# The exponential of dt from PSUM, its bounds in two instructions, and the first decays copied aside in a selective-scan kernel

## The chip, the core and the metric

The program runs on one core of a Trainium2 chip. The metric is the device time of one launch in microseconds, as the median of several runs. The engines of the core have their own instruction queues and meet only through semaphores: TensorE (PE; its weight loads are the row PEld), VectorE (DVE), ScalarE (ACT), GpSimd (POOL), and SyncE (SP), which issues the transfers.

## What is computed

The reference is a Mamba-like layer followed by a small feed-forward layer, both on `x` of shape 2 x 2048 x 256. The part that the change touches is the selective scan over 512 channels with 16 states each:

```python
delta = jax.nn.softplus(x_conv @ dt_proj_w.T + dt_proj_b)
delta = jnp.clip(delta, 0.0001, 10.0)
...
dA = jnp.exp(jnp.clip(dt[..., None] * A, -10.0, 0.0))
dBx = dt[..., None] * bt[:, None, :] * xt[..., None]
h = dA * h + dBx
hn = jnp.clip(jnp.linalg.norm(h, axis=-1, keepdims=True), 1e-06, None)
scale = jnp.where(hn > 10.0, 10.0 / hn, jnp.ones_like(hn))
h = jnp.where(t % 16 == 15, h * scale, h)
y = jnp.einsum('bn,ben->be', ct, h) + D_param * xt
```

So every 16 steps the state is rescaled by its norm, and the next 16 steps depend on that. The softplus is log(1 + exp(.)), and it is bounded to 0.0001..10.

## The kernel before

The program has two stages, one after the other. The first, `mamba_scan_phase`, does everything up to the scan's output; the second, `gate_ffn_phase`, does the gate, the output projection, the norms and the feed-forward layer. The change touches only the first.

**Tiles and chunks.** The 2048 time steps are cut into 16 tiles (i = 0 to 15) of T = 128 steps, for both batches at once, and a tile into 8 chunks (c = 0 to 7) of CH = 16 steps. Channels lie on the 128 partitions, in EG = 4 groups. The array `decay[par]` (two of them, for even and odd tiles) holds for a tile, per batch and chunk, 64 groups (channel group times state) of 16 steps. It first holds the factors dA, then the scan writes the states h over them, and GpSimd multiplies them in place by C (`weigh`).

**Three tiles at once.** `pipeline` calls `body(i, par)` on each engine. In tile i's body the scan of tile i runs, dt, the decays, B and C are made for tile i+1 (called f2 in the code), the input projection, the convolution and silu for tile i+2 (f1), the first norm for tile i+3, and the sum over states of tile i-1 (`gather_y`). Bodies -3 to 2 and 13 to 16 are written out, 3 to 12 are a hardware loop of two bodies per turn. The order of the work on each engine is written by hand, chunk by chunk, and is what the code says.

**A chunk on VectorE** (the recurrence): `bound` (L797) scales the last state of the chunk before; L888 multiplies it by the chunk's first decay (`inj`); L891 adds that to the first element of `dbx` in PSUM; L892 writes zero over the first decays of this chunk, 128 elements per partition, so that the scan starts afresh there; two scans (L901), one per batch, 1024 elements each; L907 sums the squares. After the scans stands the work for other tiles: `middle(c)` ahead of L907 and `rest(c)` behind it. ScalarE makes the squares behind each scan (L472, `squares`) and, behind L907, the scale in two steps (L476, L478, `norm_scale`), and `bound` of the next chunk waits for that.

**dt of tile i+1 before the change.** `dt_proj(e)` on TensorE writes 256 columns into `p_a` or `p_b` (L575), in turn. VectorE takes them out with bias and an upper bound (L773, `move_dt`), ScalarE computes exp and log (L429, L431, `softplus`), VectorE bounds the result (L778, `bound_dt`). Each is 4 instructions per tile, one per channel group. `dt_proj(2)` and `dt_proj(3)` wait until `move_dt` has emptied their bank. In the chunks: TensorE has groups 0 and 1 in c=0 and groups 2 and 3 in c=2, with six matmuls of `gather_y` between them; VectorE has `move_dt` 0, 1 in c=0 and 2, 3 in c=2, `bound_dt` 0, 1 in c=1 and 2, 3 in c=3.

**Decays of tile i+1.** ScalarE makes them with 64 exponentials (L463), in 12 parts whose limits are in `PART`, from c=2 on; after each part VectorE puts a lower bound on it (L804, `clip`).

**TensorE per chunk.** `make_dbx(s)` (L562) computes the input term of one batch of one chunk into PSUM. It waits until the scan that read this half of `dbx` is done: the one for batch 0 of the next chunk stands at the end of the chunk's work, the one for batch 1 at the start of the next chunk's. Between them, in the order of the code, stand dt_proj, gather_y (L626), turn_xn (L604), bc_proj (L582, L585), in_proj (L614) and turn_u (L596). L891 of a chunk waits for both halves.

Of the kernel before, what the change touches and what calls it, by code (L numbers as in the profile page):

```python
# [12 lines left out]
P = 128  # L13
T = 128
CH = 16
# [6 lines left out]
LOW = -43.0  # L22

# [7 lines left out]
def mamba_scan_phase(nc, x, xn1_d, xnt_d, y_d, xc_d, c_d, w, arenas, ident, buf):  # L31
# [23 lines left out]
    PART = (0, 5, 10, 16, 22, 27, 29, 32, 42, 48, 54, 60, 64)  # L55
# [6 lines left out]
    with ExitStack() as ctx:  # L62
# [55 lines left out]
        inj = sb("inj", [P, B, ST])  # L118

# [26 lines left out]
        s_zero = sem("s_zero")  # L146
# [209 lines left out]
        def _(act):  # L356
# [10 lines left out]
            def body(i, par):  # L367
# [84 lines left out]
                def decays(k, half):  # L452

                    if half == 0 and PART[k] % N == 0:
                        e = PART[k] // N
                        act.wait_ge(s_dt, EG * f2 + e + 1)

                        if inside(i, -1):
                            act.wait_ge(s_y_ps, EG * (i - 1) + e + 1)
# [6 lines left out]
                    if half:  # L466
                        ins.then_inc(s_decay, 1)

# [28 lines left out]
                for c in range(NCH):  # L497
                    if inside(i, 0):
                        squares(B * c)
                    new_decays(B * c)  # L500
                    if inside(i, 0):
                        squares(B * c + 1)
                        norm_scale(c)
                    if c == 0 and now:
                        softplus(0)
                        softplus(1)
# [10 lines left out]
                    if c == 2 and now:  # L517
                        softplus(2)
                        softplus(3)
                    if c == 3 and now:  # L520
                        move_bc()
# [23 lines left out]
        def _(pe):  # L545
# [4 lines left out]
            def body(i, par):  # L550
# [16 lines left out]
                def dt_proj(e):  # L567
# [4 lines left out]
                    elif e >= 2:  # L572
                        pe.wait_ge(s_dtin, EG * f2 + e - 1)
# [33 lines left out]
                def in_proj(half):  # L607
                    if half == 0:
                        pe.wait_ge(s_xnt, DT2 * (f1 + 1))
                    if inside(i, 1):  # L610
                        pe.wait_ge(s_dtin, EG * f2 + 3 + half)
# [43 lines left out]
                for c in range(NCH):  # L655
# [13 lines left out]
                    if c == 2:  # L669
                        if now:  # L670
                            dt_proj(2)
                        if old:
                            gather_y(1, 0, 6)
                        if now:
                            dt_proj(3)
# [28 lines left out]
        def _(dve):  # L704
# [12 lines left out]
            def body(i, par):  # L717
# [62 lines left out]
                def make_u():  # L780

                    dve.wait_ge(s_dt, EG * (f2 + 1))
# [47 lines left out]
                def middle(c):  # L830
                    if later and c == 6:
                        aggregate()
                    if now:
                        if c == 0:
                            move_dt(0)
                        elif c == 1:
# [4 lines left out]
                def rest(c):  # L841
                    if now:
                        if c == 0:
                            move_dt(1)
                        if c == 1:
                            bound_dt(1)
                        if c == 2:
                            move_dt(2)
                            move_dt(3)
                            clip(f2, 1 - par, 0)  # L850
                        if c == 3:
                            bound_dt(2)
                            bound_dt(3)
# [16 lines left out]
                for c in range(NCH):  # L870
# [4 lines left out]
                    first = isinstance(k, int) and k == 0  # L875
                    last = isinstance(i, int) and i == NT and c == 0
                    if (inside(i, 0) and not first) or last:
# [555 lines left out]
```

## Time and profile before

| what | value |
|---|---|
| median of 3 runs | 1572.66 us (1571.82 to 1574.42) |
| profiled execution, its own time | 1572.6 us |
| its span, first to last instruction | 1570.7 us |
| first scan starts at | 87.52 us |
| scan of tile 7 starts, scan of tile 8 starts | 627.34 us, 704.23 us |
| second stage | from about 1297 us to the end |
| granted TensorE clock, mean | 0.853 of full |

The span is 1.9 us shorter than the time of the same execution. The table's tile period of 76.89 us is one of two that alternate in the loop: the starts of the scans of tiles 1 to 12 lie 76.5 to 77.6 us apart. In the timeline a row may stand for several instructions of one kind in a row; its second number is then the time from the first one's start to the last one's end. The bracket at the end of a row is how long the engine was idle just before, and what it waited for. The granted clock of TensorE is either 1.2 or 2.4 GHz; 0.5 and 1.0 in the profile's columns.

### The profile page before, as it was taken

What the parts mean: (1) busy time and instruction counts of PE and PEld (TensorE: products, weight loads), DVE (VectorE), ACT (ScalarE), POOL (GpSimd) and SP (SyncE); (2) the same over time, 40 slices, a digit from 0 to 9 for tenths busy, and PEclk for the clock granted to TensorE, in tenths of its full rate; (3) what the DMA queues carried; (4) which work ended last, traced back from release to release, by engine and by line L of the source; (5) the groups of instructions that cost most, each with busy time, mean ns of one, the idle gap of its engine ahead of it and who ended that gap; (6) DMA issues with size and microseconds to landing.
All of it is one profiled execution on the core that took longest, in us unless ns stands there. A gap on an engine that the chain in (4) does not pass through costs nothing. (4 is left out here: it accounts for less than half of the span.)

```text
span 1570.7 us, 19994 instructions
## 1 busy us (share of the span) xinstructions
PE 1182.8 (75%) x5440; PEld 968.9 (62%) x5440; DVE 1325.0 (84%) x2124; ACT 975.9 (62%) x2452; POOL 746.6 (48%) x427
## 2 busy tenths in 40 slices
PE   2463969596959595959595969595968696799986
PEld 1342757474748484848484848474747585677775
DVE  2589898998989898989989989899998865788885
ACT  3866665757575766666666666666656313777774
POOL 0036556564647474747474747464656651111110
PEclk8765889887979697979796969797979798999998
DMA  2233232313131314141314141414140453344410
GB/s 78 54 89 60 71 77 67 80 63 82 62 82 61 95 47 95 47 95 47 101 42 103 40 112 31 115 27 115 21 109 17 106 174 117 129 156 153 151 51 27
DMA packets 80225, 127.55 MB, mean 81 GB/s; under 512 B 22160, under 2 KB 44304, under 8 KB 80144
## 3 DMA queue, kind: packets, MB, share of 16 engines
q1 hardware_dynamic: 80144, 126.67, 29.8%
q8 instruction: 26, 0.43, 0.1%
q14 instruction: 55, 0.45, 0.1%
HBM read 71.04 MB, written 29.62 MB: 64 GB/s over the span
## 5 line engine op out<-in xcount | busy, mean ns | idle before, releaser
L313 POOL TENSOR_TENSOR sb_decay<-sb_decay,sb_c_ring 128x1024 f32<-128x1024 f32 x254 | 593.0, 2356 | 515.2 <-DVE sb_inj L888 515.2
L901 DVE TENSOR_TENSOR_SCAN sb_decay<-sb_decay,dbx 128x1024 f32<-128x1024 f32 x256 | 571.5, 2274 | 14.2 <-issue 0.4
L626 PE MATMUL p_y<-sb_decay,sb_ident 128*128 128x256 f32 x1920 | 454.6, 395 | 10.8 <-ACT sb_yo L445 10.8
L463 ACT ACTIVATE sb_decay<-sb_dt,sb_a_neg 128x256 f32<-128x256 f32 x1024 | 426.7, 495 | 0.0
L626 PEld LDWEIGHTS p_y<-sb_decay,sb_ident 128*128 128x128 f32 x1920 | 374.7, 198 | 70.9 <-ACT sb_yo L445 13.7
L562 PE MATMUL dbx<-sb_bd,sb_stack 48*128 48x256 f32 x1024 | 190.5, 321 | 227.2 <-DVE sb_decay L901 215.7
L562 PEld LDWEIGHTS dbx<-sb_bd,sb_stack 48*128 48x128 f32 x1024 | 148.2, 206 | 275.3 <-DVE sb_decay L901 241.5
L472 ACT ACTIVATE sb_sq<-sb_decay 128x64 f32<-128x64 f32 x256 | 78.4, 306 | 348.3 <-DVE sb_decay L901 347.8
L804 DVE TENSOR_SCALAR sb_decay<-sb_decay 128x1280 f32<-128x1280 f32 (+1 forms) x192 | 170.3, 887 | 22.1 <-ACT sb_decay L463 22.1
L575 PE MATMUL p_a<-sb_xconv,sb_w_dt 128*128 128x256 f32 x256 | 92.7, 525 | 70.9 <-DVE sb_xconv L765 70.9
L575 PEld LDWEIGHTS p_a<-sb_xconv,sb_w_dt 128*128 128x128 f32 x256 | 64.5, 264 | 89.3 <-DVE sb_xconv L765 39.6
L753 DVE SCALAR_TENSOR_TENSOR sb_xconv<-sb_xin,sb_conv_w_sb,sb_xconv 128x256 f32<-128x256 f32 x192 | 78.7, 478 | 11.8 <-ACT sb_xconv L411 11.8
L476 ACT ACTIVATE sb_lg<-sb_n,sb_consts 128x8 f32<-128x8 f32 x128 | 38.5, 301 | 64.0 <-DVE sb_n L907 64.0
L322 POOL TENSOR_TENSOR sb_bd<-sb_mask,sb_stack 128x512 fp32r<-128x512 f32 x64 | 68.1, 1064 | 20.7 <-DMA sb_stack<-sb_stage_lo 20.7
L1089 POOL TENSOR_TENSOR sb_decay<-sb_decay 128x512 f32<-128x512 f32 x16 | 20.3, 1268 | 109.4 <-DVE sb_xr L1318 109.4
L575 PE MATMUL p_b<-sb_xconv,sb_w_dt 128*128 128x256 f32 x256 | 68.1, 414 | 0.0
L1188 PE MATMUL p_z<-sb_decay 128*128 128x256 f32 x256 | 59.7, 387 | 5.4 <-PEq L62 3.7
L907 DVE TENSOR_REDUCE sb_n<-sb_sq 128x8 f32<-128x128 f32 x128 | 36.3, 284 | 31.5 <-ACT sb_sq L472 29.2
L575 PEld LDWEIGHTS p_b<-sb_xconv,sb_w_dt 128*128 128x128 f32 x256 | 56.0, 219 | 10.5
L891 DVE TENSOR_TENSOR dbx<-dbx,sb_inj 128x128 f32<-128x128 f32 x127 | 38.1, 300 | 28.6 <-PE dbx L562 17.4
L797 DVE SCALAR_TENSOR_TENSOR sb_decay<-sb_scale,sb_decay 128x128 f32<-128x128 f32 x128 | 49.8, 389 | 14.0 <-ACT sb_scale L478 14.0
L1198 PE MATMUL p_o<-sb_decay,sb_ygT 128*128 128x256 f32 x256 | 58.8, 383 | 1.0 <-DVE sb_ygT L1280 1.0
(126 smaller groups left out, 1631.9 us busy)
## 6 DMA issues: line engine op xcount, KB each, us to landing
sb_c_ring<-c_d SPq DMA_DIRECT2D x128, 256.0 KB, 4.2
sb_stack<-sb_stage_hi SPq DMA_DIRECT2D x128, 66.0 KB, 2.4
sb_stack<-sb_stage_lo SPq DMA_DIRECT2D x128, 66.0 KB, 2.4
xc_d<-sb_xconv SPq DMA_DIRECT2D x16, 512.0 KB, 2.6
sb_stack<-sb_stage_hi SPq DMA_DIRECT2D x128, 64.0 KB, 2.3
y_d<-sb_yo SPq DMA_DIRECT2D x16, 512.0 KB, 3.0
sb_decay<-xc_d SPq DMA_DIRECT2D x16, 512.0 KB, 3.7
sb_decay<-y_d SPq DMA_DIRECT2D x16, 512.0 KB, 4.6
```

Of the source, the lines that this page charges most:

```text
L313: pl.tensor_tensor(h, h, cc, ALU.mult).then_inc(s_p, 1)
L322: pl.tensor_tensor(bd[:, k % 2, :, :, :].rearrange("p b n t -> p (b n) t"), m, v, ALU.mult).then_inc(s_bd, 1)
L463: ins = sc.activation(decay[1 - par][:, :, :, m * CH:(m + 1) * CH], dt[:, e, :].rearrange("p (b c t) -> p b c t", b=B, t=CH), ACT.Exp, sca ...
L472: sc.activation(sq[:, b, :], decay[par][:, b, c, CH - 1::CH], ACT.Square, scale=1.0 / NORM_MAX).then_inc(s_sq, 1)
L562: ins = te.matmul(dbx[:, b, e * N * CH:(e + 1) * N * CH], stack[rows, c // 2, b * E + e * P:b * E + (e + 1) * P], bd[rows, (c // 2) % 2, b ...
L575: ins = te.matmul(p_ab[e % 2][:, 0:256], w_dt[:, k, e * P:(e + 1) * P], xconv[:, k, :], start=(k == 0), stop=(k == EG - 1))
L626: ins = te.matmul(p_y[:, 0:B * T], ident[:, :], decay[1 - par][:, :, :, m * CH:(m + 1) * CH], start=(n == 0), stop=(n == N - 1))
L753: v.scalar_tensor_tensor(out=out, in0=src, scalar=conv_w[:, e, tap:tap + 1], in1=out, op0=ALU.mult, op1=ALU.add).then_inc(s_conv, 1)
L804: v.tensor_scalar(a, a, EXP_M10, None, ALU.max).then_inc(s_clip, 1)
L901: v.tensor_tensor_scan(hh, hh, dbx[:, b, :], 0.0, ALU.mult, ALU.add).then_inc(s_scan, 1)
L1188: ins = te.matmul(p_z[:, e * W:(e + 1) * W], w_z[:, c, e * P:(e + 1) * P], xnt[u % 3][:, c, :], start=(c == 0), stop=(c == DT2 - 1))
L1198: ins = te.matmul(p_o[:, b * D:(b + 1) * D], ygT[u % 2][:, e, b * T:(b + 1) * T], w_out[:, e, :], start=(e == 0), stop=(e == EG - 1))
```

## The change

ScalarE takes the exponential straight from PSUM, with the bias in the instruction (`exp_dt`), two groups in c=0 and two in c=2, ahead of the second `squares` of these chunks. VectorE's `move_dt` is gone. `bound_dt` now stands between exp and log, bounds exp(dt) to expm1(1e-4)..expm1(10), and takes two groups in one instruction, in c=0 (middle) and c=2 (rest). The log (`log_dt`) also takes two groups at once, in c=0 and c=3. `dt_proj(3)` now follows `dt_proj(2)` directly. Both, and `in_proj`, wait for `s_sp` (the exp) in place of `s_dtin` (VectorE).

For the first decays, ScalarE copies those of chunks 1 to 7 into a new array `first` at the start of a tile (`keep_first`, two instructions of 448 elements per partition, before its squares), and VectorE then writes zeros over all seven at once in c=0, behind L907. L892 remains only for c=0. The product `inj` reads `first` for c of 1 to 7. The second limit in `PART` goes from 5 to 3, so that the first part of the decays has 3 exponentials and the second 7.

```diff
-    PART = (0, 5, 10, 16, 22, 27, 29, 32, 42, 48, 54, 60, 64)
+    PART = (0, 3, 10, 16, 22, 27, 29, 32, 42, 48, 54, 60, 64)
...
-                def softplus(e):
-                    act.wait_ge(s_dtin, EG * f2 + e + 1)
-                    sc.activation(dt[:, e, :], dt[:, e, :], ACT.Exp).then_inc(s_sp, 1)
-                    act.wait_ge(s_sp, 2 * (EG * f2 + e) + 1)
-                    sc.activation(dt[:, e, :], dt[:, e, :], ACT.Ln, bias=one).then_inc(s_sp, 1)
+                def exp_dt(half):
+                    if half == 0:
+                        need(act, s_u, f2)
+                    for e in (2 * half, 2 * half + 1):
+                        act.wait_ge(s_dt_ps, EG * f2 + e + 1)
+                        sc.activation(dt[:, e, :], p_ab[e % 2][:, 0:256], ACT.Exp, bias=dt_b[:, e:e + 1]).then_inc(s_sp, 1)
+
+                def log_dt(half):
+                    act.wait_ge(s_dtin, 2 * f2 + half + 1)
+                    sc.activation(dt[:, 2 * half:2 * half + 2, :], dt[:, 2 * half:2 * half + 2, :], ACT.Ln, bias=one).then_inc(s_dt, 1)
...
+                def keep_first():
+
+                    act.wait_ge(s_clip, PARTS * (i + 1))
+                    need(act, s_r, NCH * i)
+                    for b in range(B):
+                        sc.activation(first[:, b, :, :], decay[par][:, b, 1:NCH, 0::CH], ACT.Copy).then_inc(s_first, 1)
...
                     elif e >= 2:
-                        pe.wait_ge(s_dtin, EG * f2 + e - 1)
+                        pe.wait_ge(s_sp, EG * f2 + e - 1)
...
-                def move_dt(e):
-                    if inside(i, 0) and e == 0:
-                        dve.wait_ge(s_decay, PARTS * f2)
-                    dve.wait_ge(s_dt_ps, EG * f2 + e + 1)
-
-                    v.tensor_scalar(dt[:, e, :], p_ab[e % 2][:, 0:256], dt_b[:, e:e + 1], -LOW,
-                                    ALU.add, ALU.min).then_inc(s_dtin, 1)
-
-                def bound_dt(e):
-                    dve.wait_ge(s_sp, 2 * (EG * f2 + e + 1))
-                    v.tensor_scalar(dt[:, e, :], dt[:, e, :], 1e-4, 10.0, ALU.max, ALU.min).then_inc(s_dt, 1)
+                def bound_dt(half):
+
+                    dve.wait_ge(s_sp, EG * f2 + 2 * half + 2)
+                    v.tensor_scalar(dt[:, 2 * half:2 * half + 2, :], dt[:, 2 * half:2 * half + 2, :], EXP_DT_MIN, EXP_DT_MAX,
+                                    ALU.max, ALU.min).then_inc(s_dtin, 1)
...
-                        a0 = decay[par][:, :, c, 0::CH]
+                        a0 = decay[par][:, :, 0, 0::CH] if c == 0 else first[:, :, c - 1, :]
...
-                        v.memset(a0, 0.0).then_inc(s_zero, 1)
+                        if c == 0:
+                            v.memset(a0, 0.0).then_inc(s_zero, 1)
...
-                                dve.wait_ge(s_zero, k + 1)
+                                dve.wait_ge(s_zero, 2 * i + (1 if c == 0 else 2))
...
+                    if c == 0 and inside(i, 0):
+                        dve.wait_ge(s_first, B * (i + 1))
+                        v.memset(decay[par][:, :, 1:NCH, 0::CH], 0.0).then_inc(s_zero, 1)
                     rest(c)
```

VectorE before, in tile 2, from the zeroing of chunk 0 to the scans of chunk 1 (L773 is `move_dt`):

```order
L892 MEMSET sb_decay 128x2x64
L901 SCALAR_TENSOR_TENSOR sb_decay<-sb_decay,dbx 128x1024 x2
L773 TENSOR_SCALAR sb_dt<-p_a,sb_dt_b 128x256
L907 TENSOR_REDUCE sb_n<-sb_sq 128x8
L773 TENSOR_SCALAR sb_dt<-p_b,sb_dt_b 128x256
L797 SCALAR_TENSOR_TENSOR sb_decay<-sb_scale,sb_decay 128x2x64
L888 TENSOR_TENSOR sb_inj<-sb_decay 128x128
L891 TENSOR_TENSOR dbx<-dbx,sb_inj 128x128
L892 MEMSET sb_decay 128x2x64
L901 SCALAR_TENSOR_TENSOR sb_decay<-sb_decay,dbx 128x1024 x2
```

The same place after the change (L788 is `bound_dt`, L912 the zeroing of seven chunks):

```order
L894 MEMSET sb_decay 128x2x64
L903 SCALAR_TENSOR_TENSOR sb_decay<-sb_decay,dbx 128x1024 x2
L788 TENSOR_SCALAR sb_dt<-sb_dt 128x512
L909 TENSOR_REDUCE sb_n<-sb_sq 128x8
L912 MEMSET sb_decay 128x2x448
L808 SCALAR_TENSOR_TENSOR sb_decay<-sb_scale,sb_decay 128x2x64
L889 TENSOR_TENSOR sb_inj<-sb_first,sb_decay 128x128
L892 TENSOR_TENSOR dbx<-dbx,sb_inj 128x128
L903 SCALAR_TENSOR_TENSOR sb_decay<-sb_decay,dbx 128x1024 x2
```

The two evictions from PSUM have become one bound and one large zeroing, and nothing stands between the sum into `dbx` and the scans of chunk 1 any more.

ScalarE before, from the last decays of a tile to the first chunk of tile 2:

```order
L463 ACTIVATE sb_decay<-sb_dt,sb_a_neg 128x16x16 x4
L381 ACTIVATE sb_xt<-sb_xt,sb_rstd 128x256 x2
L472 ACTIVATE sb_sq<-sb_decay 128x64 x2
L476 ACTIVATE sb_lg<-sb_n,sb_consts 128x8
L478 ACTIVATE sb_scale<-sb_lg 128x8
L429 ACTIVATE sb_dt<-sb_dt 128x256
L431 ACTIVATE sb_dt<-sb_dt,sb_consts 128x256
L429 ACTIVATE sb_dt<-sb_dt 128x256
L431 ACTIVATE sb_dt<-sb_dt,sb_consts 128x256
```

The same place after the change (L482 is `keep_first`, L487 the squares, L435 `exp_dt`, L439 `log_dt`):

```order
L384 ACTIVATE sb_xt<-sb_xt,sb_rstd 128x256 x2
L482 ACTIVATE sb_first<-sb_decay 128x448 x2
L487 ACTIVATE sb_sq<-sb_decay 128x64
L435 ACTIVATE sb_dt<-p_a,sb_dt_b 128x256
L435 ACTIVATE sb_dt<-p_b,sb_dt_b 128x256
L487 ACTIVATE sb_sq<-sb_decay 128x64
L491 ACTIVATE sb_lg<-sb_n,sb_consts 128x8
L493 ACTIVATE sb_scale<-sb_lg 128x8
L439 ACTIVATE sb_dt<-sb_dt,sb_consts 128x512
```

The copies now stand ahead of the first squares, and the two exponentials, which need both banks of `dt_proj`, ahead of the second.

## Rows read from the trace of the kernel before

**Rows 1.** The page's first part: busy us of each engine.

```profile
PE 1182.8 (75%) x5440; PEld 968.9 (62%) x5440; DVE 1325.0 (84%) x2124; ACT 975.9 (62%) x2452; POOL 746.6 (48%) x427
```

**Rows 2.** Busy time by stretch, tile 7, chunks 0 to 3: from:to, length, engines, PEclk.

```profile
627.34:658.09 30.75, 29.91 (x153) 24.43 (x152) 27.93 (x38) 17.27 (x50) 20.40 (x11) 0.99 0.23 60
```

**Rows 3.** VectorE's waits in the first stage: us in total, times, longest us.

```profile
DVE sb_n L907 <- ACT sb_sq L472: 28.9, 51, 1.7
DVE dbx L891 <- PE dbx L562: 17.4, 24, 2.5
```

**Rows 4.** Timeline of VectorE in tile 7: start us, us, engine, line, what.

```profile
649.90 0.17 DVE L892 MEMSET sb_decay<- 128x128 f32 x1
650.19 4.46 DVE L901 TENSOR_TENSOR_SCAN sb_decay<-sb_decay,dbx 128x1024 f32<-128x1024 f32 x2
...
658.09 0.30 DVE L891 TENSOR_TENSOR dbx<-dbx,sb_inj 128x128 f32<-128x128 f32 x1 [0.37 <-PE dbx L562]
...
667.40 0.30 DVE L891 TENSOR_TENSOR dbx<-dbx,sb_inj 128x128 f32<-128x128 f32 x1
```

**Rows 5.** Timeline of TensorE in tile 7.

```profile
631.86 0.73 PE L562 MATMUL dbx<-sb_bd,sb_stack 48*128 48x256 f32 x4 [0.84 <-DVE sb_decay L901]
...
656.83 1.22 PE L562 MATMUL dbx<-sb_bd,sb_stack 48*128 48x256 f32 x8
...
665.08 1.22 PE L562 MATMUL dbx<-sb_bd,sb_stack 48*128 48x256 f32 x8
```

**Rows 6.** Timeline of TensorE and of VectorE in tile 6, chunk 4.

```profile
580.50 3.64 PE L614 MATMUL p_a<-sb_work,sb_w_in 128*128 128x256 f32 x8
...
590.50 0.30 DVE L891 TENSOR_TENSOR dbx<-dbx,sb_inj 128x128 f32<-128x128 f32 x1 [0.82 <-PE dbx L562]
```

**Rows 7.** Timeline of ScalarE and of VectorE in tile 7, chunk 7.

```profile
696.55 0.29 ACT L472 ACTIVATE sb_sq<-sb_decay 128x64 f32<-128x64 f32 x1
...
699.47 0.29 DVE L907 TENSOR_REDUCE sb_n<-sb_sq 128x8 f32<-128x128 f32 x1 [1.22 <-ACT sb_sq L472]
```

**Rows 8.** Instructions grouped by line and shape, whole span: busy us, mean ns.

```profile
L892 DVE MEMSET sb_decay<- 128x128 f32 x128 | 21.1, 165 | 14.4 <-DVE sb_decay L804 0.2
...
L778 DVE TENSOR_SCALAR sb_dt<-sb_dt 128x256 f32<-128x256 f32 x64 | 16.6, 281 | 0.8 <-ACT sb_dt L431 0.8
...
L773 DVE TENSOR_SCALAR sb_dt<-p_a,sb_dt_b 128x256 f32<-128x256 f32 x32 | 15.0, 468 | 3.8 <-PE p_a L575 3.8
...
L804 DVE TENSOR_SCALAR sb_decay<-sb_decay 128x512 f32<-128x512 f32 x16 | 6.4, 402 | 1.4 <-ACT sb_decay L463 1.4
```

**Rows 9.** Timeline of ScalarE and of VectorE in tile 7, chunk 0.

```profile
629.66 0.31 ACT L472 ACTIVATE sb_sq<-sb_decay 128x64 f32<-128x64 f32 x1 [3.65 <-DVE sb_decay L901]
631.84 0.31 ACT L472 ACTIVATE sb_sq<-sb_decay 128x64 f32<-128x64 f32 x1 [1.86 <-DVE sb_decay L901]
...
632.38 0.48 DVE L773 TENSOR_SCALAR sb_dt<-p_b,sb_dt_b 128x256 f32<-128x256 f32 x1
633.08 0.39 DVE L797 SCALAR_TENSOR_TENSOR sb_decay<-sb_scale,sb_decay 128x128 f32<-128x128 f32 x1 [0.21 <-ACT sb_scale L478]
```

**Rows 10.** Timeline of TensorE at the start of tile 6, then of tile 0.

```profile
551.04 2.94 PE L575 MATMUL p_b<-sb_xconv,sb_w_dt 128*128 128x256 f32 x8
553.91 1.21 PE L562 MATMUL dbx<-sb_bd,sb_stack 48*128 48x256 f32 x8
...
90.18 2.97 PE L575 MATMUL p_b<-sb_xconv,sb_w_dt 128*128 128x256 f32 x8
```

**Rows 11.** Timeline of VectorE and of TensorE in tile 14, then of VectorE in tile 15.

```profile
1197.16 0.30 DVE L891 TENSOR_TENSOR dbx<-dbx,sb_inj 128x128 f32<-128x128 f32 x1
...
1195.46 1.22 PE L562 MATMUL dbx<-sb_bd,sb_stack 48*128 48x256 f32 x8
...
1252.02 0.30 DVE L891 TENSOR_TENSOR dbx<-dbx,sb_inj 128x128 f32<-128x128 f32 x1 [2.52 <-PE dbx L562]
```

**Rows 12.** Timeline of ScalarE in tile 0, chunk 0.

```profile
92.02 0.31 ACT L472 ACTIVATE sb_sq<-sb_decay 128x64 f32<-128x64 f32 x1 [1.86 <-DVE sb_decay L901]
```

More of the change, by code:

```diff
@@ L22 @@
 LOW = -43.0
+EXP_DT_MIN = math.expm1(1e-4)
+EXP_DT_MAX = math.expm1(10.0)
 def need(eng, sem, value):
@@ L118, in mamba_scan_phase @@
         inj = sb("inj", [P, B, ST])
+        first = sb("first", [P, B, NCH - 1, ST])
         zeros = work[:, 0:GR * B * N].rearrange("p (k n) -> p k n", k=GR)
@@ L145, in mamba_scan_phase @@
         s_c = [[sem(f"s_c{b}{h}") for h in range(2)] for b in range(B)]
-        s_zero = sem("s_zero")
+        s_first, s_zero = sem("s_first"), sem("s_zero")
         s_dbx, s_scan, s_sq, s_n2, s_lg, s_scale = (sem(n) for n in ("s_dbx", "s_scan", "s_sq", "s_n2", "s_lg", "s_scale"))
@@ L455, in decays @@
                         e = PART[k] // N
-                        act.wait_ge(s_dt, EG * f2 + e + 1)
+                        act.wait_ge(s_dt, 2 * f2 + e // 2 + 1)
                         if inside(i, -1):
@@ L497, in body @@
                 for c in range(NCH):
+                    if c == 0 and inside(i, 0):
+                        keep_first()
                     if inside(i, 0):
                         squares(B * c)
+                    if c == 0 and now:
+                        exp_dt(0)
                     new_decays(B * c)
+                    if c == 2 and now:
+                        exp_dt(1)
                     if inside(i, 0):
@@ L504, in body @@
                     if c == 0 and now:
-                        softplus(0)
-                        softplus(1)
+                        log_dt(0)
                     if c == 1 and soon:
@@ L516, in body @@
                         move_xnt()
-                    if c == 2 and now:
-                        softplus(2)
-                        softplus(3)
                     if c == 3 and now:
+                        log_dt(1)
                         move_bc()
@@ L610, in in_proj @@
                     if inside(i, 1):
-                        pe.wait_ge(s_dtin, EG * f2 + 3 + half)
+                        pe.wait_ge(s_sp, EG * f2 + 3 + half)
                     for e in (2 * half, 2 * half + 1):
@@ L671, in body @@
                             dt_proj(2)
+                            dt_proj(3)
                         if old:
                             gather_y(1, 0, 6)
-                        if now:
-                            dt_proj(3)
                         if soon:
@@ L842, in rest @@
                     if now:
[L843 to L845 removed]
+                        if c == 2:
                             bound_dt(1)
[L847 to L849 removed]
                             clip(f2, 1 - par, 0)
[L851 to L853 removed]
                         if c == 4:
@@ L874, in body @@
                         clip(i, par, PARTS - 1)
-                    first = isinstance(k, int) and k == 0
+                    first_chunk = isinstance(k, int) and k == 0
                     last = isinstance(i, int) and i == NT and c == 0
-                    if (inside(i, 0) and not first) or last:
+                    if (inside(i, 0) and not first_chunk) or last:
                         h = bound(i, par, c)
@@ L883, in body @@
                             dve.wait_ge(s_clip, PARTS * (i + 1))
-                        a0 = decay[par][:, :, c, 0::CH]
+                        a0 = decay[par][:, :, 0, 0::CH] if c == 0 else first[:, :, c - 1, :]
                         d0 = dbx[:, :, :].rearrange("p b (s t) -> p b s t", t=CH)[:, :, :, 0]
-                        if not first:
+                        if not first_chunk:
                             dve.wait_ge(s_hs, k)
@@ L891, in body @@
                             v.tensor_tensor(d0, d0, inj[:, :, :], ALU.add).then_inc(s_inj, 1)
-                        v.memset(a0, 0.0).then_inc(s_zero, 1)
+                        if c == 0:
+                            v.memset(a0, 0.0).then_inc(s_zero, 1)
                         for b in range(B):
                             if b == 0:
-                                if not first:
+                                if not first_chunk:
                                     dve.wait_ge(s_inj, k)
-                                dve.wait_ge(s_zero, k + 1)
+                                dve.wait_ge(s_zero, 2 * i + (1 if c == 0 else 2))
                                 early(c)
@@ L907, in body @@
                         v.tensor_reduce(n2[:, :, :], sq[:, :, :].rearrange("p b (e n) -> p b e n", e=EG), AX_X, ALU.add).then_inc(s_n2, 1)
+                    if c == 0 and inside(i, 0):
+                        dve.wait_ge(s_first, B * (i + 1))
+                        v.memset(decay[par][:, :, 1:NCH, 0::CH], 0.0).then_inc(s_zero, 1)
                     rest(c)
```

4 lines of the change are left out of this document (1 added, 3 removed).

## The prediction

> **What bounds the kernel now.** I read the busy shares first: VectorE is busy 1325.0 us of 1570.7, TensorE 1182.8 [rows 1]. That says VectorE, and the change takes work off VectorE; but a share is an average over stages. So I then took one ordinary tile, 7, and asked at each chunk what VectorE waits for last. In chunks 0 to 3 TensorE is busy 29.91 of 30.75 us, more than VectorE with 27.93 [rows 2]. The waits of VectorE say where this bites: 24 times it stands at L891, the sum into `dbx`, until TensorE has delivered [rows 3]. Read one by one in the timeline, twelve of the 24 are the sum for chunk 4 in tiles 1 to 12, six the sum for chunk 5 (tiles 1, 3, 4, 6, 9, 11), and six lie in tile 15.
>
> In tile 7, TensorE starts at 631.86, when the second scan of chunk 0 ends, and has no idle time until its product for chunk 4, begun at 656.83, is done at 658.05; VectorE's sum for chunk 4 starts at 658.09 [rows 4, 5]. So from the end of chunk 0 to chunk 4 the tile is TensorE's, and the change takes no work from TensorE: it moves four matmuls of `dt_proj(3)` forward by six matmuls of `gather_y`. Behind chunk 4 VectorE has the lead again: the product for chunk 5 is ready at 665.08 + 1.22 = 666.30, and its sum starts at 667.40 [rows 4, 5]. In tiles like tile 6 that is not so: there the first half of in_proj takes 3.64 us, a stretch at 1.2 GHz, and the sum for chunk 5 waits 0.82 us for TensorE [rows 6]. In chunk 7 ScalarE is the late one: its squares follow its decays without idle time at 696.55, and VectorE waits 1.22 us [rows 7]; these decays start from the convolution's end on VectorE in chunk 6, so whatever VectorE gains before that is kept.
>
> **What is removed.** (a) The zeroings of chunks 1 to 7. One is 0.165 us [rows 8], but on the path it costs from its start to the scan's start: 650.19 - 649.90 = 0.29 us [rows 4]. The sum into `dbx` ahead of it is waited for either way, so I take 0.29 for each of the seven, 2.0 us per tile. (b) The four evictions and four bounds, by their means of 0.468 and 0.281 us [rows 8], 3.0 us per tile of VectorE's busy time; two bounds of 512 elements come in their place, 0.402 us each by the clip of the same width [rows 8]. In chunks 0 and 1 the removed ones filled waits for ScalarE, so nothing is gained there; in chunks 2 and 3 about 0.9 us is (0.7 in chunk 2, 0.2 in chunk 3, where a larger clip takes part of it back).
>
> **What of it stays.** By the bound found above, the gains in chunks 1 to 3 (three zeroings, 0.87, and 0.9) only lengthen the wait at the sum for chunk 4, from 0.37 to about 2.1 us. That of chunk 7 lengthens the wait behind ScalarE. What is left:
> - Tiles 1 to 12: chunks 5 and 6, 12 x 2 x 0.29 = 7.0 us. Chunk 4 too where the sum for chunk 5 does not wait, 6 x 0.29 = 1.7 us; its slack there is 1.1 us.
> - Tile 13 has the same structure without the wait at chunk 5: 3 x 0.29 = 0.9 us. Tile 14 has no in_proj: the sum for chunk 4 starts at 1197.16 with its product done at 1196.68, so 0.44 us of the gains ahead of it stay, and all four zeroings behind it, as ScalarE waits for VectorE in its chunk 7: 1.6 us [rows 11]. Tile 15 waits for TensorE at every sum (2.52 us at that of chunk 2 [rows 11]), so only the zeroing behind the last sum counts: 0.3 us.
> - Tile 0 waits for TensorE at no sum, so nearly all gains stay, about 2.4 us; but it pays in chunk 0 (below) about 1.2: 1.2 us net.
>
> Together 7.0 + 1.7 + 0.9 + 1.6 + 0.3 + 1.2 = 12.7 us. The second stage is untouched, and I put the time ahead of the first scan at no change.
>
> **What is added, and what hides it.** (c) `keep_first`, two copies of 448 strided elements on ScalarE. They can start when `inj` of chunk 0 is done, near 626.6, and the first squares come at 629.66, after 3.65 us of idle time [rows 9]. The nearest row is the squares themselves, 64 elements of the same stride in 0.31 us: two copies cost 0.6 us at least and, if all of that row went by the element, 4.3 us. I take 1.1 to 1.8, well inside the 3.0 us of cover. Behind the first squares stand the two exponentials, some 0.9 us in 1.86 us of idle time [rows 9]. At the upper end of the copies the second squares would be about 0.6 us late.
> The Trainium skill, SBUF — State Buffer, section "Door 1: The DMA port swizzle", says that accesses with a stride above 16 bytes cross to a new line each time and pay a penalty, which speaks against this change. By the squares row a penalty is possible; by the cover it leaves the sum as it is.
> (d) The large zeroing, 896 elements: at least 0.165 us, at most 7 x 0.165 = 1.2 us [rows 8]. I take the upper half, about 1.0, since nothing shows that the short one is mostly start-up. It has the place between L907 and `bound`, 632.38 to 633.08 [rows 9], so it overshoots by 0.3 us, into the slack of 2.1 us before chunk 4: nothing.
> The Trainium skill, VectorE: DVE Perf Modes, section "Zero memsets can be issued as uint32 (trn2)", says that a memset takes one cycle per element; by its 0.96 GHz that is an estimate of 0.93 us.
> (e) A new wait. `exp_dt(1)` of the first half needs `dt_proj(1)`, and ScalarE's second squares of chunk 0 now stand behind it. In tile 6, with the clock low at the start, `dt_proj(1)` runs 551.04 to 553.98 and the exponential would end near 554.5, where the second squares would have started at 554.2, the end of the scans [rows 10]: some 0.4 us late, again in the slack before chunk 4. In tile 0 it ends at 93.15 while the squares started at 92.02 [rows 10, 12]: 1.6 us late, of which I count 1.2, since VectorE already waited there for an eviction. This is the price in tile 0.
> (f) When the low clock ends is not the same in every tile: in tile 7 the products after `dt_proj` were already fast, in tile 6 `dt_proj` fills the time up to the end of chunk 0's scans (553.91, [rows 10]). With a new tile period these offsets shift. If it ends later, TensorE's stretch starts later and there is nothing to hide it. Between 0 and 0.3 us per tile; I take 1.0 us in all.
>
> **Sum.** The profiled execution took 1572.6 us, the median is 1572.66, so they stand level. 1572.6 - 12.7 + 1.0 = 1560.9 us.
>
> **Rivals.** (A) VectorE is the bound throughout, so all that it loses counts. For: 84% busy [rows 1]. Per tile 3.0 + 2.0 - 0.8 - 1.0 = 3.2 us, less what filled waits, some 2.3 us x 16 = 37 us: 1536 us. Against: the wait at the sum for chunk 4 in each of twelve tiles, which no part of the change shortens. 7%.
> (B) Slower: the low clock at the tile's start. If `dt_proj` and the two products behind it run wholly at 1.2 GHz in most tiles, TensorE's stretch starts late as in tile 0, where `dt_proj(1)` ended 1.2 us after the scans' end (93.15 against 91.9), and the two products take 1.2 us in place of 0.6 each: up to 2.3 us x 14 tiles = 32 us, against 12.7: 1592 us. It decides from 0.9 us per tile. Against: in the loop TensorE starts `dt_proj` about 2 us ahead of the first scan, in tile 0 only 0.9. 6%.
> (C) The gain is given back in part: several tiles a few tenths later at the start, or low stretches in in_proj in all twelve tiles in place of six. Each such tile costs up to 0.8 us [rows 6] and its 0.29: 6 x 1.1 = 6.6, giving 1567.5 us. 15%; within 0.2% of no change with more of the same, 1571 us: 8%.
> (D) The reverse: the low stretches in in_proj vanish, six tiles gain up to 1.1 us each: 1554 us. 10%.
> My forecast, 1556 to 1565 us, has the remaining 54%.
>
> 0.2% of the time is 3.1 us, about what a measurement of this kernel can tell from no change. Faster by more than that: forecast, A, C's first part and D, 86%; the same, 8%; slower, 6%. The range from 1552 to 1569 us holds the forecast, D and C's first part, 79%, and takes in the bounds of the unknown costs.
>
> **What would show it.** Right: the sum for chunk 4 starts no earlier after a tile's first scan than before (30.75 us in tile 7); the wait there is still there in tiles 1 to 12 and has grown to 1.5 to 2.3 us; the scans start 0.4 us behind the start of the sum in chunks 1 to 7; the wait behind ScalarE's squares in chunk 7 is 1.5 us; the tile periods are 76 to 77 us; the copies end before the first squares. Wrong: a large zeroing above 1.2 us, copies that push the squares, TensorE idle between chunks 1 and 4, or TensorE's product for batch 1 of chunk 1 starting more than 4.6 us after a tile's first scan.

## The result and the profile after

The changed kernel takes 1567.14 us (median of 8 runs, 1566.61 to 1568.86), the kernel before 1572.66: a ratio of 0.9967, 95% interval 0.9958 to 0.9975. The gain is 5.5 us where 11.7 was forecast. The profiled execution took 1566.6 us with a span of 1564.7, against 1572.6 and 1570.7 before.

The page's first part, after ([rows 1] before):

```profile
PE 1177.4 (75%) x5440; PEld 965.0 (62%) x5440; DVE 1292.3 (83%) x1932; ACT 997.7 (64%) x2452; POOL 738.6 (47%) x427
```

VectorE lost 32.7 us of busy time and the program 5.5 us. Its waits in the first stage, after (us in total, times, longest us; [rows 3] before):

```profile
DVE sb_n L909 <- ACT sb_sq L487: 35.3, 52, 1.8
DVE dbx L892 <- PE dbx L580: 32.4, 28, 1.7
...
DVE sb_decay L912 <- issue: 11.5, 16, 0.7
DVE sb_decay L815 <- issue: 7.0, 4, 2.0
...
DVE sb_dt L788 <- ACT sb_dt L435: 2.3, 2, 1.9
```

The wait for TensorE at the sum into `dbx` (L892, before L891) has doubled, from 17.4 to 32.4 us. That was foreseen. Two rows are new, and both name no engine, only "issue": VectorE waited for nothing that the profile records. L912 is the large zeroing; L815 is a clip of the decays that the change does not touch.

Tile 7 after, on VectorE, from chunk 3's scans to chunk 4's ([rows 4] before):

```profile
648.45 4.46 DVE L903 TENSOR_TENSOR_SCAN sb_decay<-sb_decay,dbx 128x1024 f32<-128x1024 f32 x2
...
656.43 0.30 DVE L892 TENSOR_TENSOR dbx<-dbx,sb_inj 128x128 f32<-128x128 f32 x1 [0.76 <-PE dbx L580]
656.85 4.46 DVE L903 TENSOR_TENSOR_SCAN sb_decay<-sb_decay,dbx 128x1024 f32<-128x1024 f32 x2
```

The tile's first scan starts at 625.54, so the sum for chunk 4 comes at 30.89 us, where it came at 30.75, still held by TensorE, and the scan follows the sum's start by 0.42 us instead of 0.70. Chunk 0 of the same tile, ScalarE and VectorE ([rows 9] before):

```profile
625.75 1.84 ACT L482 ACTIVATE sb_first<-sb_decay 128x448 f32<-128x448 f32 x2 [2.91 <-issue]
627.86 0.31 ACT L487 ACTIVATE sb_sq<-sb_decay 128x64 f32<-128x64 f32 x1 [0.27 <-DVE sb_decay L903]
628.08 0.46 ACT L435 ACTIVATE sb_dt<-p_a,sb_dt_b 128x256 f32<-128x256 f32 x1
628.43 0.46 ACT L435 ACTIVATE sb_dt<-p_b,sb_dt_b 128x256 f32<-128x256 f32 x1
629.92 0.96 DVE L788 TENSOR_SCALAR sb_dt<-sb_dt 128x512 f32<-128x512 f32 x1
630.04 0.31 ACT L487 ACTIVATE sb_sq<-sb_decay 128x64 f32<-128x64 f32 x1 [1.14 <-DVE sb_decay L903]
...
631.80 0.81 DVE L912 MEMSET sb_decay<- 128x896 f32 x1 [0.72 <-issue]
632.46 0.36 DVE L808 SCALAR_TENSOR_TENSOR sb_decay<-sb_scale,sb_decay 128x128 f32<-128x128 f32 x1
```

The two copies take 1.84 us and end 0.27 us before the first squares; the exponentials fit between the squares. In chunk 7 VectorE waits 1.45 us for ScalarE's squares ([rows 7]: 1.22).

**Where the time went, part by part.** The lengths run from scan start to scan start, after less before, from the two timelines, beside the terms of the prediction (a zeroing taken from chunk c shortens the step from chunk c-1 to c).

| part | forecast, us | changed kernel | run 1 (below) |
|---|---|---|---|
| tiles 1 to 12, chunks 0 to 3 | -3.5 | -0.04 | -3.29 |
| same, chunk 4 | -1.7 | -5.04 | -5.10 |
| same, chunks 5 and 6 | -7.0 | -6.41 | -6.11 |
| same, chunk 7 | +3.5 | +9.63 | +3.17 |
| tile 0 | -1.2 | -0.29 | -0.51 |
| tile 13 | -0.9 | -1.24 | -0.01 |
| tile 14 | -1.6 | -1.94 | -1.95 |
| tile 15 | -0.3 | -0.89 | -0.27 |
| ahead of the first scan | 0 | +0.16 | -0.38 |
| behind the last scan (second stage) | 0 | +0.09 | +3.00 |
| offsets (f) | +1.0 | in the rows above | in the rows above |
| span | -11.7 | -5.98 | -11.43 |

Chunk 7 lost 6.1 us more than forecast, nearly all of it in tiles 4, 6, 8 and 10 (1.6 to 2.1 us longer than before, the others 0.3), and chunks 0 to 3 grew by 1.4 and 1.3 us in tiles 5 and 11, while they shrank in the others. Behind tiles 4, 6, 8 and 10 the hardware loop (tiles 3 to 12, two a turn) jumps back. VectorE at the end of tile 6, after and then before:

```profile
620.47 1.22 DVE L782 TENSOR_TENSOR sb_xconv<-sb_xconv,sb_work 128x1024 f32<-128x1024 f32 x1
623.27 0.70 DVE L815 TENSOR_SCALAR sb_decay<-sb_decay 128x1024 f32<-128x1024 f32 x1 [1.58 <-issue]
```

```profile
623.64 1.22 DVE L765 TENSOR_TENSOR sb_xconv<-sb_xconv,sb_work 128x1024 f32<-128x1024 f32 x1
625.06 0.69 DVE L804 TENSOR_SCALAR sb_decay<-sb_decay 128x1024 f32<-128x1024 f32 x1 [0.20 <-ACT sb_decay L463]
```

In the changed kernel the first clip behind the jump stands still for 2.04, 1.58, 1.63 and 1.73 us in front of tiles 5, 7, 9 and 11: 7.0 us. The queue of instruction packets carries more, after and then before:

```profile
q14 instruction: 75, 0.61, 0.1%
```

```profile
q14 instruction: 55, 0.45, 0.1%
```

That is twenty more packets of 8 KB. At each of the four jumps two of them start 0.7 to 1.0 us behind the start of silu's last product (L782), about 2 us ahead of the clip that stands still, where one did before (at L765).

What the stall does further shows in tile 5, on TensorE, in the changed kernel and then in run 1, which has no stall there:

```profile
472.23 0.74 PE L580 MATMUL dbx<-sb_bd,sb_stack 48*128 48x256 f32 x4
474.14 0.74 PE L580 MATMUL dbx<-sb_bd,sb_stack 48*128 48x256 f32 x4 [1.17 <-DVE sb_decay L903]
474.81 8.86 PE L644 MATMUL p_y<-sb_decay,sb_ident 128*128 128x256 f32 x32
```

```profile
471.38 1.22 PE L580 MATMUL dbx<-sb_bd,sb_stack 48*128 48x256 f32 x8
472.52 7.17 PE L644 MATMUL p_y<-sb_decay,sb_ident 128*128 128x256 f32 x32
```

VectorE's late scan leaves TensorE idle for 1.17 us, and the gather behind it takes 8.86 us instead of 7.17: the granted clock over it is 0.81, and 1.00 in run 1, so part of it ran at 1.2 GHz. Every sum up to chunk 4 comes later: +1.4 us in tile 5, +1.3 in tile 11.

### The profile page after: what moved, and what is told of

The parts are those of the page before. It is cut to its first block and busy times, and to the rows that moved or that the text cites. A ratio compares the mean times of both kernels' runs of the same rounds, so it can differ in the third digit from the quotient of the medians.

```text
span 1564.7 us, 19822 instructions
## 1 busy us (share of the span) xinstructions
PE 1177.4 (75%) x5440; PEld 965.0 (62%) x5440; DVE 1292.3 (83%) x1932; ACT 997.7 (64%) x2452; POOL 738.6 (47%) x427
## 5 line engine op out<-in xcount | busy, mean ns | idle before, releaser
L487 ACT ACTIVATE sb_sq<-sb_decay 128x64 f32<-128x64 f32 x256 | 78.6, 307 | 290.1 <-DVE sb_decay L903 288.4
L815 DVE TENSOR_SCALAR sb_decay<-sb_decay 128x768 f32<-128x768 f32 (+2 forms) x192 | 169.4, 882 | 27.7 <-ACT sb_decay L471 20.7
L892 DVE TENSOR_TENSOR dbx<-dbx,sb_inj 128x128 f32<-128x128 f32 x127 | 38.1, 300 | 43.8 <-PE dbx L580 32.4
L593 PEld LDWEIGHTS p_b<-sb_xconv,sb_w_dt 128*128 128x128 f32 x256 | 56.1, 219 | 10.4
```

Of the source, the lines that this page charges most:

```text
L487: sc.activation(sq[:, b, :], decay[par][:, b, c, CH - 1::CH], ACT.Square, scale=1.0 / NORM_MAX).then_inc(s_sq, 1)
L593: ins = te.matmul(p_ab[e % 2][:, 0:256], w_dt[:, k, e * P:(e + 1) * P], xconv[:, k, :], start=(k == 0), stop=(k == EG - 1))
L815: v.tensor_scalar(a, a, EXP_M10, None, ALU.max).then_inc(s_clip, 1)
```

## The experiments

Theory L: the missing time comes from where VectorE's loop stands in its program, which the change moves by making the unrolled tiles ahead of it shorter (the loop begins at its instruction 458 before, at 412 after). Rival W (S in the first two expectations): the new work itself makes that clip late.

**1. The changed kernel, pushed back to where it stood.** 92 waits that are fulfilled anyway, 46 instructions, at the start of VectorE's program, none of them in the loop:

```diff
             dve.wait_ge(s_ident, 2)
+            for _ in range(92):
+                dve.wait_ge(s_ident, 2)
```

> The changed kernel with 46 more wait instructions at the start of VectorE's program, each on a semaphore value that is already reached, so that its loop stands 46 instructions further on in its code, where the loop of the kernel before began; no other edit. Theory L (code loading at the jump back of VectorE's loop costs 1.58 to 2.04 us, four times, 7.0 us, and depends on where the loop stands in the code): the idle time of VectorE before the first lower bound (L815) of tiles 5, 7, 9 and 11 falls to some 0.2 us, and the time to about 1561 us, ratio to before 0.9925 to 0.9935. Rival S (the idle time belongs to the work, a wait that the profile does not name): it stays, time 1567 us, ratio 0.9967.

Measured: 1561.61 us, ratio to before 0.9928 (0.9916 to 0.9941). The waits behind issue at L817 (L815 of the changed kernel) are gone, and instruction packets are 55 again. The end of tile 6 again:

```profile
616.45 1.22 DVE L784 TENSOR_TENSOR sb_xconv<-sb_xconv,sb_work 128x1024 f32<-128x1024 f32 x1
617.87 0.69 DVE L817 TENSOR_SCALAR sb_decay<-sb_decay 128x1024 f32<-128x1024 f32 x1 [0.20 <-ACT sb_decay L471]
```

46 instructions that do nothing make the kernel 5.5 us faster, and it comes within 0.7 us of the forecast.

**2. The same with 200 waits**, 100 instructions.

> The same with 100 more wait instructions, so that VectorE's loop begins 100 instructions further on. Theory L: the idle time at the four jumps back is another than in the changed kernel, between 0.2 and 3 us each, and the time follows it one to one. Rival S: idle time and time as in the changed kernel, 1567 us.

Measured: 1568.75 us, ratio 0.9978 (0.9969 to 0.9987), with the stall back:

```profile
DVE sb_decay L817 <- issue: 7.0, 4, 2.0
```

So it is the place, not the extra time at the start.

**3. The kernel before, moved by 54 instructions** (108 waits, as above), its loop from 512.

> The kernel before, with 108 waits that are already fulfilled at the start of VectorE's program (54 more instructions there, none in the loop), so that VectorE's loop begins at instruction 512 of its program, where it stalled in the changed kernel with 100 more instructions. Theory L (the 7 us that the changed kernel lost at the jumps back come from where the loop stands in VectorE's program, not from what the change does): VectorE's first clip of tiles 5, 7, 9 and 11 waits 1.4 to 2.0 us each behind nothing but issue, and the time is 1572 + 5.8 to 7 = 1577.8 to 1579. Rival W (the stall needs the new work, such as ScalarE's exponential or the copies, beside the jump): the time stays at 1572 and these clips wait 0.2 us as before.

Measured: 1582.67 us, ratio 1.0063 (1.0048 to 1.0078):

```profile
DVE sb_decay L806 <- issue: 5.8, 4, 1.6
...
q14 instruction: 76, 0.62, 0.1%
```

The kernel before, with no part of the change, pays 9.4 us for its place. W falls. The stalls are 5.8 us of it; the profiled execution is 8.0 us longer, and chunk 1 alone grew by 1.2 us in each of tiles 5 and 7, behind a stall.

**4 and 5. Other places** for the changed kernel, 176 waits (88 instructions) and 68 (34).

> The changed kernel with 176 fulfilled waits ahead (88 instructions), VectorE's loop from instruction 500 to 838 of its program. So far the loop beginning at 458 never stalled (four kernels), and those beginning at 412, 430, 439 and 512 did. If it is a matter of the distance from the loop's begin to the next block of 256 instructions of the program (512), 500 stalls as 412 to 439 do or more; if 458 to 511 are all free of it, the first clips of tiles 5, 7, 9 and 11 wait 0.2 us and the time is near 1561.

> The changed kernel with 68 fulfilled waits ahead (34 instructions), VectorE's loop from instruction 446 to 784 of its program, between 439, which stalled, and 458, which did not. Either the first clips of tiles 5, 7, 9 and 11 wait some 1.6 us each behind issue (1567), or 0.2 us (1561); the run narrows where the border lies.

Measured in one run each: 1569.16 and 1582.25 us. Both stall. The second stalls twice at each jump:

```profile
DVE sb_decay L810 <- issue: 8.4, 4, 2.2
DVE sb_decay L817 <- issue: 6.6, 4, 1.8
```

The two kernels and the twelve runs, by the first and last instruction of VectorE's loop:

| loop | kernels | packets of queue 14 | waits behind issue at the jump, us |
|---|---|---|---|
| 458 to 793...820 | before, runs 1, 8, 9, 10, 11, 12 | 55 | none |
| 412 to 750 | changed | 75 | 7.0 |
| 430 to 765 | run 6, dt part alone | 75 | 5.8 |
| 439 to 801 | run 7, first decays alone | 75 | 6.1 + 5.7 |
| 446 to 784 | run 5 | 75 | 6.6 + 8.4 |
| 500 to 838 | run 4 | 75 | 8.0 |
| 512 to 850 | run 2 | 75 | 7.0 |
| 512 to 870 | run 3 | 76 | 5.8 |

The Trainium skill, Runtime: NRT & Kernel Launch, section "Instruction fetch mechanics", says that instructions are fetched in blocks of 256 ahead of execution and that a taken branch to a place outside the two blocks at hand waits for a fetch. That the stall stands behind a taken jump and comes with more instruction packets agrees with that. The places themselves do not sort by it: counted in 256s from the program's first instruction, the loops from 412 and 430 lie within two blocks and stall, while those from 458 reach into a third and do not, and blocks that begin elsewhere do not part the seven places either. By these measurements the rule gives the kind of cost, not its place. So the runs show that the place decides; that the fetching of instructions is what costs the time is inferred from the packets. Which beginnings are free they do not settle: 458 was, six others between 412 and 512 were not, and the loop is longer than one such block in all of them.

**6 and 8. The dt part alone; 7 and 9. The first decays alone**, each as written and then with its loop moved to 458 (56 and 38 waits).

> Only the first half of the change: exp from PSUM, bounds in two instructions, dt_proj(3) moved, the limits in PART; the first decays are zeroed chunk by chunk as before. Theory T (from the end of chunk 0 to the sum for chunk 4 the tile is TensorE's): the sum for chunk 4 still starts 30.75 us after the first scan, so apart from jumps back and low clock stretches the time is that of before, 1570 to 1574 us. Rival A (VectorE's busy time counts): some 1 to 1.5 us per tile less, 1550 to 1557 us.

> The dt part alone (ScalarE's exponential from PSUM, bounds in two instructions, no copies, the eight small zeroings kept), with VectorE's loop begun at instruction 458 by 56 fulfilled waits ahead, where the kernel before begins it. Theory L: the 5.8 us of issue waits at the jumps back go, and the time falls from 1575.6 to 1570 (1568.5 to 1571); what the dt part brings is then 1.5 to 3 us, a gain of chunks 2 and 3 that TensorE's products mostly take. Rival W: 1575.6 again. Second question, whether the dt part costs anything: at 1572 or above it would be worth nothing or a loss, since tile 0's first chunk pays about 1.9 us for ScalarE's exponential.

> Only the second half of the change: first decays copied aside, zeroed seven chunks at once; dt as before. Theory T: 0.25 to 0.29 us for each of chunks 5 and 6 and, where TensorE allows, chunk 4, some 0.6 to 0.9 us per tile: 1560 to 1563 us where the jumps back cost nothing, up to 1568 where they do. Rival A: seven times 0.29 us less one large zeroing of 1.5 us, per tile 0.5 us.

> The first-decays part alone (copies by ScalarE, seven chunks zeroed at once, softplus as before), with VectorE's loop begun at instruction 458 by 38 fulfilled waits ahead. Theory L: the 11.8 us of issue waits around the jumps back (6.1 at the first clips, 5.7 at the sums right behind the tile's start) go, and the time falls from 1583.5 to 1571.7 (1569 to 1573). Rival W: 1583 again. If both halves come to about 1570 to 1572 alone while the whole change came to 1561.6 at this loop start, their gains are not a sum: together they must move something that neither moves alone.

| kernel | as written, us | ratio | loop at 458, us | ratio |
|---|---|---|---|---|
| dt part alone | 1575.61 | 1.0024 (1.0012 to 1.0036) | 1574.94 | 1.0009 (1.0000 to 1.0017) |
| first decays alone | 1583.46 | 1.0074 (1.0061 to 1.0087) | 1566.99 | 0.9968 (0.9955 to 0.9981) |
| both | 1567.14 | 0.9967 (0.9958 to 0.9975) | 1561.61 | 0.9928 (0.9916 to 0.9941) |

The first decays' 16.5 us between the two places is more than either half is worth, and says that a judgement of either half by one build would have been wrong. The dt part's expected 1570 did not come: its 5.8 us of stalls went, but its time fell by 0.7 us only, as the profiles have it because the tiles got 3.5 us shorter and the second stage 2.1 us longer. Alone it is worth nothing, or costs a little. And at one place the halves bring +1.6 and -6.3 us, but together -10.4. The profile shows what they move together. In spans: chunk 4 of tiles 1 to 12 changes by -1.2 us (dt), +0.7 (first decays) and -5.1 (both). First decays alone, tile 6, chunk 4, VectorE and GpSimd, and below it both:

```profile
581.75 1.04 POOL L323 TENSOR_TENSOR sb_bd<-sb_mask,sb_stack 128x512 fp32r<-128x512 f32 x1
581.95 1.66 DVE L816 TENSOR_SCALAR sb_decay<-sb_decay 128x1536 f32<-128x1536 f32 x1
```

```profile
578.64 1.04 POOL L325 TENSOR_TENSOR sb_bd<-sb_mask,sb_stack 128x512 fp32r<-128x512 f32 x1
...
579.91 1.02 DVE L817 TENSOR_SCALAR sb_decay<-sb_decay 128x1536 f32<-128x1536 f32 x1
```

The same clip takes 1.66 us when it starts inside GpSimd's product and 1.02 us when that is over. With both halves VectorE waits 1.0 to 1.2 us at the sum for chunk 4, GpSimd goes on meanwhile, and in tiles 1 to 12 the two miss each other (0.93 to 1.05 us). With the first decays alone VectorE waits there for 0.3 us at most, and they meet in all twelve (1.58 to 1.67). Before, the clip starts in the last 0.2 to 0.5 us of the product (1.01 to 1.26). Wherever it starts inside, in the kernel before, in run 9 and in run 11, it ends 0.82 us after the product does, whatever the overlap, as it would if it stood still until the product is over. The Trainium skill, SBUF — State Buffer, section "SBUF: two separate sides", says that GpSimd and a VectorE instruction that works in a mode with two ports share a pair of them, and that whichever starts first holds it for its whole instruction. The trace agrees, by the 0.82 us; in which mode the clip works it does not show.

The clip is not all of chunk 4, though. In the kernel before, the sum for chunk 5 waits for TensorE's slow in_proj in six of tiles 1 to 12 (chunk 4 takes 9.8 us or more), in run 1 and in the changed kernel in four. The other tiles take 8.8 us where they took 9.3: 0.29 us of it is the zeroing, and some 0.2 are the clip, silu's product and `bound`, which all run a little shorter where they miss GpSimd.

**10. The large zeroing in two**, one per batch, with 86 waits ahead so that the loop begins at 458:

```diff
-                        v.memset(decay[par][:, :, 1:NCH, 0::CH], 0.0).then_inc(s_zero, 1)
+                        for q in range(B):
+                            v.memset(decay[par][:, q, 1:NCH, 0::CH], 0.0).then_inc(s_zero, 1)
```

> The changed kernel with its large zeroing (128x896) issued as two of 128x448, one for each batch, and VectorE's loop begun at instruction 458 by 86 fulfilled waits ahead; to be compared with the changed kernel with 46 instructions ahead (1561.6). Reading 1 (the 0.72 us that VectorE stands idle ahead of each large zeroing is part of the instruction's own work, by its number of elements, some 1.7 ns each): the two have idle and duration of half each, together again 1.5 us, and the time stays at 1561.6 within 1. Reading 2 (it is a fixed price of the instruction, or of its pattern in three dimensions): with two of a simpler pattern the idle is gone or doubled, the tile's first chunk moves by 0.7 us, and the time stays the same in the tiles where chunk 4 waits for TensorE, so 1561 to 1562 still; the trace tells the readings apart, not the time.

Measured: 1561.54 us, ratio 0.9918 (0.9905 to 0.9931), as run 1. Grouped by line, the run and then the changed kernel (busy us, mean ns, idle before):

```profile
L915 DVE MEMSET sb_decay<- 128x448 f32 x32 | 13.8, 432 | 10.6 <-issue 10.6
```

```profile
L912 DVE MEMSET sb_decay<- 128x896 f32 x16 | 12.9, 805 | 11.5 <-issue 11.5
```

Idle and duration together are 0.33 + 0.43 = 0.76 us for 448 elements, 0.72 + 0.81 = 1.53 us for 896: 1.7 ns an element both times. Reading 1 holds; the idle time belongs to the instruction.

**11 and 12. Taking work off TensorE where it binds.** The B and C projections go from the end of chunk 3 to chunk 4, ahead of (run 11) or behind (run 12) the input projection; ScalarE's moves go with them, and the third group's gather wholly to chunk 5; 92 waits ahead:

```diff
                     if c == 3:
                         if old:
                             gather_y(1, 6, N)
-                        if now:
-                            bc_proj()
                     if c == 4:
+                        if now:
+                            bc_proj()
                         if soon:
                             in_proj(0)
                             in_proj(1)
-                        if old:
-                            gather_y(2, 0, 8)
...
-                            gather_y(2, 8, N)
+                            gather_y(2, 0, N)
```

> The changed kernel with 46 instructions ahead (1561.6), and one piece of TensorE's work taken out of the stretch in which it binds: the B and C projections (24 matmuls, 3.86 us at the high clock) issue at the head of chunk 4 and no longer at the end of chunk 3, ScalarE's two moves of their result behind them in chunk 4, and the first half of the gather for the third group (16 matmuls, 3.6 us) goes from chunk 4 to chunk 5. Theory T (chunks 0 to 3 of a tile end when TensorE's product for chunk 4 ends, so what VectorE gains there is hidden): the wait of 1.0 to 1.2 us before the sum for chunk 4 goes, chunk 3 takes 7.65 us as in tile 0, where no gather runs, in place of 8.6 to 8.85, chunk 4 then has 9.0 us of TensorE's work at the high clock (8.75 to 9.3), and a tile is shorter by 0.6 to 1.1 us, so 1561.6 - 14 x 0.85 = 1550 (1546 to 1554). Rival V (that wait only stands in for another one that comes due at the same time, or the projections' new place makes their readers late): the time stays at 1560 to 1563, or rises where chunk 4 becomes TensorE's.

> As the run with the B and C projections at the head of chunk 4, but behind the in-projection there. Theory T: TensorE's work in chunk 4 is the same, so the time is the same within 1 us (1546 to 1554); what may differ is which half of chunk 4 runs at the low clock. Rival V: 1560 to 1563.

Measured: 1586.08 us, ratio 1.0084 (1.0070 to 1.0098), and 1601.09 us, ratio 1.0177 (1.0163 to 1.0191). The first half of theory T came as written: chunk 3 takes 7.74 us with no wait at the sum for chunk 4, and chunks 0 to 3 of tiles 1 to 12 are 15.6 us shorter than before. So TensorE did bind there. But its chunks 5 and 6 there are 26.3 us longer than before. Tile 6, chunk 5, on TensorE, ScalarE and VectorE:

```profile
594.37 7.07 PE L645 MATMUL p_y<-sb_decay,sb_ident 128*128 128x256 f32 x32
...
601.48 0.38 ACT L453 ACTIVATE sb_yo<-p_y 128x256 f32<-128x256 f32 x1 [1.00 <-PE p_y L645]
601.76 0.59 ACT L458 ACTIVATE sb_stage_hi<-p_c 128x512 fp32r<-128x512 f32 x1
...
602.38 0.69 DVE L801 TENSOR_TENSOR sb_stage_lo<-p_c,sb_stage_hi 128x512 fp32r<-128x512 f32 x1 [2.01 <-ACT sb_stage_hi L458]
```

ScalarE's move of the gathered group is written ahead of its split of u, the gather now ends 6.7 us into the chunk, and VectorE waits for the split behind it, here 2.01 us, in most tiles 3.7: 51.7 us in all where it was 13.2 (run 12: 61.3). And with the wait before chunk 4 gone the clip met GpSimd's product again (1.67 to 1.77 us in every tile). So another wait took the place of the one removed, by my own move of the gather; a version that keeps half the gather in chunk 4 wasn't tried.

The best version measured is run 1 (and 10, level with it): 1561.6 us, 0.7% below the kernel before, with nothing added but instructions that do nothing.

## Why the prediction was wrong

- **What bounds the kernel** was right. The sum for chunk 4 stays where TensorE puts it (30.7 to 31.0 us behind the first scan in ten of the tiles 1 to 12), the gains of chunks 1 to 3 went into that wait, and run 11 shows the other side. The wait grew to 0.7 to 1.3 us and not to 1.5 to 2.3, since chunk 0, which should have stayed level (0.3 us of overshoot, less a zeroing of 0.29), grew by 0.7 to 1.0.
- **The step that failed is the sum**: "12.7 us" of gain and 1.0 of offsets had no term for the loop's place in VectorE's program, and neither had a rival. The change took 46 instructions from the unrolled tiles ahead of the loop; the four jumps back then stall VectorE for 7.0 us directly, and chunks 0 to 3 of tiles 5 and 11, where TensorE's clock falls behind it, cost 2.7 us more. Run 1 gives 5.5 us of it back in the median, run 3 shows the same cost without the change.
- **(a) The small zeroings** at 0.29 us: chunks 5 and 6 measured 0.28 and 0.25 on average. Right.
- **(b) Evictions and bounds**: chunk 2 gained 0.71 us in the dt part alone as forecast. A bound takes 0.64 us on average, not 0.40. "Chunk 4 too ..., 1.7 us" was mis-sized: 5.0. Of the 3.3 us more, 2.1 come from two tiles fewer that wait there for a slow in_proj, and 1.2 from a clip and its neighbours that no longer meet GpSimd (0.2 us in each of six tiles). This made up for part of the miss.
- **(c) The copies** at 1.1 to 1.8 us: 1.84 for the two, hidden in all tiles. Each takes 0.97 us for 448 elements, where the log of 512 elements without a stride takes 0.71 (L439, on average), so the penalty that the prediction cites from the Trainium skill fits these numbers; no run copies the same elements without the stride.
- **(d) The large zeroing** at 1.0 us: 1.5 with the idle time ahead of it, above the bound of 1.2 that I had named as showing me wrong. The prediction's second estimate, 0.93 us by the Trainium skill, lies above the duration alone, 0.81 us, and far below the 1.53 us with the idle time. The large zeroing is the larger part of what chunk 0 grew by, still into the slack before chunk 4.
- **(e) The new wait in tile 0** at 1.2 us: chunk 0 there is 1.9 us longer. In the dt part alone, which has the wait and no large zeroing, it is 1.3 us longer (runs 6 and 8), so the wait behind the second exponential was sized right. What failed is the "nothing" for (d): tile 0 waits for TensorE nowhere, and has no slack to hide it. Its rows:

```profile
93.51 0.47 ACT L435 ACTIVATE sb_dt<-p_b,sb_dt_b 128x256 f32<-128x256 f32 x1 [2.40 <-PE p_b L593]
...
94.02 0.43 DVE L788 TENSOR_SCALAR sb_dt<-sb_dt 128x512 f32<-128x512 f32 x1 [1.87 <-ACT sb_dt L435]
...
95.35 0.81 DVE L912 MEMSET sb_decay<- 128x896 f32 x1 [0.71 <-issue]
```

- **(f) and the rivals.** Rival C named 1567.5 us, almost the measured time, with tiles that start late on a low clock. Two such tiles came, but behind the stall, and its low stretches in the input projection did not become more (four tiles with a chunk 4 of 9.8 us or more, where six had it). So its number is right by luck, and most of its cause is not. D's mechanism came in two of its six tiles. A and B did not come.

The time lies in the range, but the forecast by itself, 1556 to 1565, was missed, and the gain is less than half of what was forecast. Run 1's 1561.6 owes part of its agreement to luck, two errors that cancel (chunk 4's 3.4 us more gain, the second stage's 3.0 us more cost).

## What to carry to other kernels

When an edit changes how many instructions stand ahead of a hardware loop, compare the issue waits at the jump and the count of instruction packets before judging the edit: here the place alone moved one and the same kernel by 5 to 21 us, more than the edit was worth. Test each half at the same place of the loop. A wait on one engine can be what keeps two others apart, so a gain that ends in a wait may still shorten the next step, and two halves of a change need not add up.

## What was not expected of the hardware

- The stall at a taken jump, 1.2 to 2.2 us each and in runs 5 and 7 twice per jump, by nothing but position; 55 packets of instructions without it, 75 or 76 with it.
- A memset of 448 and of 896 elements with a stride of 64 bytes costs 1.7 ns an element, nearly half of which the profile shows as idle time ahead of it.
- What lies behind the last scan took 3.0 us more in run 1 (1.3 to 3.4 in runs 6 to 10) and 0.1 in the changed kernel (0.0 to 0.3 in runs 2, 4, 5, 11 and 12). The second stage's first product, in run 1 and then before:

```profile
1301.95 6.24 PE L1195 MATMUL p_z<-sb_decay 128*128 128x256 f32 x16 [3.71 <-PEq L64]
```

```profile
1316.22 3.69 PE L1188 MATMUL p_z<-sb_decay 128*128 128x256 f32 x16 [3.72 <-PEq L62]
```

The granted clock from the last scan to the first gate is 0.67 in run 1 and 0.79 before. Why it differs stays open.
